# Products of a tile of ones on TensorE ahead of and behind the transposes of the second FFN's input

## The chip, the cores and the metric

The kernel runs on all eight cores of one Trainium2 chip, in two dies of four. Each core computes two tiles of 128 tokens of the result; there is no traffic between cores. The metric is the device time of one execution on the slowest core, in microseconds. Before the change three runs took 357.04, 360.44 and 356.52 us; their median is 357.04.

## What is computed

The reference is a network of two layers on hidden states of 4 x 512 x 256, with a layer norm behind each of four parts:

```
x = layernorm(x + attention0(x))   # 16 heads, low-rank q and kv, rotary part
x = layernorm(x + ffn0(x))         # silu(up) * gate, ternary weights
x = layernorm(x + attention1(x))   # differential attention, causal, 16 heads
x = layernorm(x + ffn1(x))         # below
```

The second FFN, ahead of which the change lies, has weights of 256 x 1024 (gate, up) and 1024 x 256 (down), reduced to three values per group of 64:

```
gu = einsum('bsd,hd->bsh', x, wq_gu);  gate, up = split(gu)
h  = silu(gate) * up
hn = h * rsqrt(mean(h * h) + eps)
return einsum('bsh,dh->bsd', hn, wq_p)
```

## The kernel before

Each engine has an instruction stream of its own, written out by hand in the order in which it runs; semaphores tie them together. TensorE's stream (line 904 on) starts with 22 products of `ones`, a tile of 128 x 128 ones in float32 that GpSimd has just set; they write the first 128 columns of bank 7 of the accumulators `ps`, and nothing reads them. Then come the low-rank projections, the first attention, the first FFN, the second attention (`scores1`, `transposes1`, `pv1`, `otrans1`, `oproj1`), and the second FFN.

Around the change the order of the work is this. Attention 1 ends with `oproj1(PAIRS1 - 1)` on TensorE: eight records from `wo` and `oT` (a float32 product is two records in the trace). VectorE adds it to the core's own two tiles `yo` (`y_added1`, L1832) and takes the statistics (`stats`, L477 and L481), GpSimd computes the inverse deviation (`rstd_of`, L487 to L492), ScalarE normalises the first tile (`normalize`, L499) and VectorE the second (L505). `transposed` (L515) waits for both and has TensorE transpose the four blocks of 128 x 128 into bank 0. ScalarE copies them as float16 to `fxh` (L520), and VectorE takes the remainder `fxl` (L524).

`ffn_pe` then runs four steps of up and gate (`up_gate`), each 16 products of weights `wug`, eight with `fxh` and eight with `fxl`, all 128 x 256. Step t uses the bank pair (2, 0 or 6) of a ring of three, so the fourth waits for `h` of the first. Behind each step ScalarE computes a sigmoid (L648), VectorE two products (L664, L670), ScalarE a copy `fhh` and a square, GpSimd the remainder `fhl` (L570; the last one VectorE). `down` (16 products a step in two banks) runs three steps behind; ahead of the last one TensorE sums the squares with two columns of `ones` (16 records), from which ScalarE and GpSimd make the factor `frms` (L657, L582). VectorE adds the result (L695), and a last normalisation and a store follow. All matmuls but the transposes go through the helper `mm`, so they have the line L907.

Of the kernel before, what the change touches and what calls it, by code (L numbers as in the profile page):

```python
# [25 lines left out]
P = 128  # L26
# [5 lines left out]
NH0, QL, KVL, DN, DR, DV = 16, 192, 64, 128, 64, 128  # L32
LORA = QL + KVL + DR
UNREAD_PRODUCTS = 22
NG = 4
HG0 = NH0 // NG
DE = 1024
# [8 lines left out]
GROUP = 64  # L46
QUARTER = 3 * NC * DE // NG
PIECE = QUARTER // 3
# [4 lines left out]
UNITS = 2 * TB  # L53
UNITS0 = NG * UNITS
QUADS0 = UNITS0 // 4
# [13 lines left out]

UNITS1 = NG * 2 * OWN  # L70
PAIRS1 = UNITS1 // 2
# [9 lines left out]
COLBLOCKS_AT1 = (-7, -6, -5, -5)  # L81
PIECES = 3 * NG
PIECES_AT1 = (-5, -3, -1, 1, 3, 5, 7, 9, 11, 13, 15, 16)
# [63 lines left out]
def prep0(n, at):  # L147
# [4 lines left out]
    g, rest = divmod(n - at, UNITS)  # L152
    return g + 2 if rest == 0 and (2 if at < 2 else 1) <= g + 2 < NG else None

# [50 lines left out]
def build(nc, ins, out):  # L205
    ctx = ExitStack()
    with ctx:
# [4 lines left out]
        def sb(region, name, shape, dt):  # L212
            size = 2 if dt in (F16, BF16) else 4
            n = size
            for x in shape[1:]:
                n *= x
            at = where[region]
            where[region] = at + (n + 31) // 32 * 32
            return nc.alloc_sbuf_tensor_at(name, list(shape), dt, offset=at)
# [10 lines left out]
        ones = sb("common", "ones", [P, P], F32)  # L230
# [130 lines left out]
        ps = ctx.enter_context(nc.psum_tensor("ps", [P, 8, 512], F32))  # L361
# [145 lines left out]
        def half_bank(bank):  # L507
            return ps[:, bank, :].rearrange("p (c n) -> p c n", c=NC)

        def transposed(pe, f, w, hf, bank):  # L510
            tiles = f.y[:, f.halves[hf], :]
            pe.wait_ge(f.norm[w], 2 * hf + 2)
            for c in range(NC):
                for i in range(2):
                    last = nc.tensor.transpose(half_bank(bank)[:, c, bass.ts(i, P)], tiles[:, i, bass.ts(c, P)], ident[:])  # L515
            last.then_inc(f.xt[w], 1)
# [105 lines left out]
        def ffn_pe(pe, mm, f, hook=nothing):  # L622
            for t in range(f.steps + f.ring):
                if t < f.steps:
                    up_gate(pe, mm, f, t)
                if f.rms and t == f.steps + f.ring - 1:
                    square_sums(pe, mm, f)
                if t >= f.ring:
                    down(pe, mm, f, t - f.ring)
                hook(t)  # L630
# [274 lines left out]
        def _(pe):  # L905
            def mm(o, l, rr, start, stop):
                return nc.tensor.matmul(o, l, rr, start=start, stop=stop)  # L907
# [5 lines left out]
                return mm(o, ll_, rh, False, stop)  # L913

            pe.wait_ge(s_cst, 1)
            for _ in range(UNREAD_PRODUCTS):
                mm(ps[:, 7, 0:P], ones[:], ones[:], True, True)
            pe.wait_ge(s_ll, 1)
            for t in range(TB):  # L920
                pe.wait_ge(s_xl, 2 * t // TB + 1)
# [347 lines left out]
            oproj1(PAIRS1 - 1)  # L1269

            transposed(pe, f1, PRE, 0, PRE_BANK[0])
            pe.wait_ge(a1.ffw, PIECES)
            ffn_pe(pe, mm, f1)

# [703 lines left out]
```

## Time and profile before

| | us |
|---|---|
| median of three runs | 357.04 |
| profiled execution | 356.9 |
| span of its slowest core (core 4) | 355.1 |
| spans of the eight cores | 352.1 to 355.1 |
| TensorE busy | 306.2 (86% of the span) |
| VectorE, ScalarE, GpSimd busy | 226.6, 195.2, 191.2 |

The span runs from a core's first instruction to its last. Busy time says how long an engine worked, not that the kernel waited for it; which of them holds up the end is told by the chain of waits, followed back from the last instruction.
### The profile page before, as it was taken

Reading aid. Unit: us, or ns where it says so; the run is one execution under the profiler, and the core shown is the slowest. Engines: PE = TensorE matmul, PEld = TensorE weight load, DVE = VectorE, ACT = ScalarE, POOL = GpSimd, SP = SyncE. Lnnn points to the kernel's source line nnn. Section 1 sums busy time; section 2 is a strip of 40 time slices with the busy share of each in tenths; the row PEclk is TensorE's granted clock in tenths of the full one; section 3 lists DMA queues with packets and bytes.
Section 4 is the critical chain, followed back from the end, with each engine's and each line's share of the span. In section 5 each row is a group of like instructions: output and inputs, shape, how many; then the busy total and the mean of one; then the engine's idle time right before and its main releaser. Section 6 shows DMA issues by size and latency. Waiting matters only on the chain.

```text
span 355.1 us, 5941 instructions; the slowest of 8 cores (352.1 to 355.1 us)
## 1 busy us (share of the span) xinstructions
PE 306.2 (86%) x2122; PEld 254.7 (72%) x2122; DVE 226.6 (64%) x384; ACT 195.2 (55%) x474; POOL 191.2 (54%) x194
## 2 busy tenths in 40 slices
PE   8699438999999999999789785779999999885792
PEld 8676326788788787787678765568888888764582
DVE  1547473348788677344487798578868677673272
ACT  3245155974657547444456656275776747863360
POOL 0200880866376495993146536655877637883042
PEclk9858888999999999999999897699999999999695
DMA  6942896610101100004461410112100101000000
GB/s 171 257 120 48 224 313 214 195 32 0 31 2 30 31 3 0 2 0 154 206 162 56 104 38 30 59 30 62 60 2 0 61 0 60 2 2 0 2 0 30
DMA packets 13757, 24.78 MB, mean 70 GB/s; under 512 B 1952, under 2 KB 8992, under 8 KB 13600
## 3 DMA queue, kind: packets, MB, share of 16 engines
q1 hardware_dynamic: 13728, 24.40, 23.1%
q8 instruction: 17, 0.28, 0.3%
q14 instruction: 12, 0.10, 0.1%
HBM read 22.04 MB, written 0.26 MB: 63 GB/s over the span
## 4 chain that ended last, share of the span: by engine, by line
PE 42%; DVE 9%; POOL 4%; ACT 4%; issue 3%; POOLq 0%; DVEq 0%; ACTq 0%
PE ps L907 38%; PE ps L1015 1%; PE ps L1182 1%; PE ps L515 1%; PE ps L1204 1%; DVE ql L1819 1%; POOL fhl L570 1%; DVE yo L1832 1%; ACT fsig L648 1%; DVE bnst L477 1%; POOL rstd L490 1%; DVE fs L1839 1%; DVE w1l L1724 1%; DVE p L1801 0%; POOL wug L717 0%
## 5 line engine op out<-in xcount | busy, mean ns | idle before, releaser
L1614 DVE TENSOR_REDUCE negm<-ps 128x2 f32<-128x1024 f32 (+3 forms) x32 | 26.3, 822 | 31.0 <-PE ps L907 30.9
L1321 ACT ACTIVATE E<-ps,negm 128x512 f32<-128x512 f32 (+3 forms) x64 | 33.2, 530 | 7.7 <-DVE negm L1614 7.3
L907 PE MATMUL ps<-kTh,qh 128*128 128x256 f32 (+2 forms) x64 | 25.0, 390 | 12.3 <-DVE ql L1667 11.0
L832 POOL TENSOR_TENSOR ql<-qf,qh 128x1024 fp32r<-128x1024 f32 x6 | 14.3, 2387 | 36.9 <-ACT qh L1340 36.9
L822 POOL TENSOR_TENSOR swp<-swp,sinq 64x1024 f32<-64x1024 f32 x7 | 16.6, 2370 | 22.2 <-DMA swp<-qf 21.8
L907 PEld LDWEIGHTS ps<-kTh,qh 128*128 128x128 f32 x64 | 12.5, 195 | 18.4 <-issue 17.0
L907 PE MATMUL ps<-pT,c 128*64 128x128 f32 x320 | 24.0, 280 | 0.9 <-DVE oT L1635 0.9
L711 POOL TENSOR_TENSOR fm<-fm,fs 128x512 bf16<-128x512 bf16 x10 | 11.6, 1160 | 23.6 <-DVE fm L1841 23.6
L907 PE MATMUL ps<-v,pT 128*128 128x256 f32 x96 | 23.4, 380 | 0.0
L1015 PE MATMUL ps<-ident,E 128*128 128x128 f32 x160 | 23.2, 276 | 0.0
L907 PEld LDWEIGHTS ps<-pT,c 128*64 128x64 f32 x320 | 17.3, 136 | 7.2 <-issue 7.1
L570 POOL TENSOR_TENSOR fhl<-fhf,fhh 128x512 fp32r<-128x512 f32 x10 | 12.8, 1276 | 17.5 <-ACT fhh L635 17.5
L907 PE MATMUL ps<-kTl,qh 128*128 128x256 f32 (+2 forms) x64 | 21.6, 338 | 0.0
L907 PE MATMUL ps<-kTh,ql 128*128 128x256 f32 (+2 forms) x64 | 21.6, 338 | 0.0
L1349 ACT ACTIVATE pT<-ps 128x512 f32<-128x512 f32 (+1 forms) x16 | 8.8, 547 | 21.4 <-PE ps L1015 21.4
L1437 ACT ACTIVATE E<-ps,negm 128x256 f32<-128x256 f32 (+1 forms) x32 | 18.5, 594 | 1.3 <-DVE negm L1786 1.2
L1330 ACT ACTIVATE qf<-ps 128x512 f32<-128x512 f32 x16 | 9.6, 598 | 17.0 <-PE ps L907 17.0
L1015 PEld LDWEIGHTS ps<-ident,E 128*128 128x128 f32 x160 | 18.0, 143 | 0.4 <-issue 0.3
L907 PEld LDWEIGHTS ps<-v,pT 128*128 128x128 f32 x96 | 17.1, 191 | 1.7
L823 POOL TENSOR_TENSOR qf<-qf,cosq 64x1024 f32<-64x1024 f32 x7 | 18.0, 2568 | 0.0
L826 POOL TENSOR_TENSOR qf<-qf,swp 64x1024 f32<-64x1024 f32 x7 | 17.3, 2471 | 0.5
L1786 DVE TENSOR_REDUCE negm<-ps 128x2 f32<-128x512 f32 (+1 forms) x16 | 15.3, 954 | 3.5 <-PE ps L907 3.2
(252 smaller groups left out, 1011.6 us busy)
## 6 DMA issues: line engine op xcount, KB each, us to landing
raw<-in_w1qkv SPq DMA_DIRECT2D x16, 256.0 KB, 3.3
wraw<-in_ffn SPq DMA_DIRECT2D x3, 1024.0 KB, 10.2
wraw<-in_ffn SPq DMA_DIRECT2D x1, 3072.0 KB, 12.1
rawqn<-in_w0qn SPq DMA_DIRECT2D x4, 512.0 KB, 4.6
rawo<-in_w0o SPq DMA_DIRECT2D x4, 512.0 KB, 5.6
swp<-qf SPq DMA_DIRECT2D x16, 128.0 KB, 2.3
wo<-in_w1o SPq DMA_DIRECT2D x4, 512.0 KB, 4.4
rawpe<-in_w0pe SPq DMA_DIRECT2D x4, 256.0 KB, 4.2
```

Of the source, the lines that this page charges most:

```text
L570: op.tensor_tensor(hidden(fhl, t), wide(fhf[:, t % 2]), r(hidden(fhh, t)), ALU.subtract).then_inc(f.hl, 1)
L711: op.tensor_tensor(fm_, fm_, fs_, ALU.mult).then_inc(s_fwp, 1)
L822: nc.gpsimd.tensor_tensor(w_, w_, sinq[64:128, :].unsqueeze(1).broadcast_to([64, 2, S]), ALU.mult).then_inc(s_rope_mul, 1)
L823: nc.gpsimd.tensor_tensor(q_[64:128], q_[64:128], cosq[64:128, :].unsqueeze(1).broadcast_to([64, 2, S]), ALU.mult).then_inc(s_rope_mul, 1)
L826: nc.gpsimd.tensor_tensor(q_[64:128], q_[64:128], w_, ALU.add).then_inc(s_rope_out, 1)
L832: nc.gpsimd.tensor_tensor(ql0[:, at[0], at[1]], q_, r(qh0[:, at[0], at[1]]), ALU.subtract).then_inc(a0.projlo, 1)
L907: return nc.tensor.matmul(o, l, rr, start=start, stop=stop)
L1015: last = nc.tensor.transpose(o[:, bass.ts(k, P)], E0[:, n % 2, j, bass.ts(k, P)], ident[:])
L1321: last = nc.scalar.activation(E0[:, n % 2, j, 0:kw(i)], o[:, 0:kw(i)], ACT.Exp, bias=negm[:, n % 4, j:j + 1], accum_out=lsum[:, n % 8, j:j ...
L1437: last = nc.scalar.activation(E1[slot][:, j], o[:, 0:WIDTH1[slot]], ACT.Exp, bias=negm[:, n % 4, j:j + 1], accum_out=lsum[:, n % 8, j:j + 1])
L1614: nc.vector.tensor_reduce(negm[:, n % 4, :], o[:, :, 0:kw(unit0(n)[1])], axis=AX.X, op=ALU.max, negate=True).then_inc(a0.negmax, 1)
L1786: nc.vector.tensor_reduce(negm[:, n % 4, :], o[:, :, 0:WIDTH1[slot]], axis=AX.X, op=ALU.max, negate=True).then_inc(a1.negmax, 1)
```

## The change

A helper `unread(count)` issues `count` products of `ones` with `ones` into the first 128 columns of bank 7. The 22 at the start of the kernel now go through it. 17 more are issued behind the last output projection and ahead of the four transposes, with no wait of their own, and four more directly behind the transposes, ahead of the FFN's wait for its weights and for `fxh`. Nothing reads what they write; the FFN's third step later starts new sums in that bank. No other engine's stream changes.

```diff
+UNREAD_BESIDE_NORM = 17
+UNREAD_BESIDE_HIGH = 4
...
+            def unread(count):
+
+                for _ in range(count):
+                    mm(ps[:, 7, 0:P], ones[:], ones[:], True, True)
+
             pe.wait_ge(s_cst, 1)
-            for _ in range(UNREAD_PRODUCTS):
-                mm(ps[:, 7, 0:P], ones[:], ones[:], True, True)
+            unread(UNREAD_PRODUCTS)
...
+            unread(UNREAD_BESIDE_NORM)
             transposed(pe, f1, PRE, 0, PRE_BANK[0])
+            unread(UNREAD_BESIDE_HIGH)
             pe.wait_ge(a1.ffw, PIECES)
             ffn_pe(pe, mm, f1)
```

## Rows read from the trace of the kernel before

**Rows 1.** Spans and mean granted clock of the cores.

```profile
core 0: 354.9 us, clock 0.920
core 4: 355.1 us, clock 0.926
```

**Rows 2.** Chain that ended last, core 4: start us, us, what.

```profile
325.95 0.88 DVE yo L1832 x2
...
331.82 9.48 PE ps L907 x64
...
342.52 1.29 POOL fhl L570
...
343.86 4.63 PE ps L907 x32
```

**Rows 3.** Busy time and granted clock by stretch, core 4.

```profile
core 4: us, PE busy (x) PEld busy (x) DVE busy (x) ACT busy (x) POOL busy (x), PEclk, DMA share, GB/s
320.00:325.87 5.87, 4.92 (x24) 3.80 (x22) 1.15 (x3) 2.64 (x7) 2.52 (x10) 1.00 0.00 0
325.87:329.93 4.06, 0.00 (x0) 0.00 (x1) 2.28 (x9) 0.60 (x1) 1.18 (x4) 0.98 0.00 0
322.33:323.86 1.53, 0.60 (x6) 0.36 (x4) 0.88 (x2) 1.17 (x4) 0.87 (x4) 1.00 0.00 0
329.93:331.82 1.89, 1.12 (x4) 0.74 (x5) 0.11 (x1) 0.72 (x2) 0.00 (x0) 0.50 0.00 0
331.82:336.60 4.78, 4.78 (x23) 3.33 (x24) 1.12 (x2) 1.76 (x2) 0.00 (x0) 0.50 0.02 3
336.70:343.14 6.44, 6.44 (x58) 5.88 (x56) 5.03 (x8) 4.82 (x9) 3.18 (x3) 1.00 0.00 0
343.86:346.61 2.75, 2.75 (x24) 2.75 (x25) 1.37 (x3) 1.16 (x2) 0.00 (x0) 1.00 0.00 0
346.61:348.49 1.88, 1.86 (x10) 1.57 (x9) 0.00 (x0) 0.26 (x1) 0.69 (x1) 0.56 0.00 0
```

**Rows 4.** TensorE's instructions in order of time, core 4: start us, us, what.

```profile
318.41 0.63 PE L1204 MATMUL ps<-ident,osb 128*128 128x128 f32 x4 [0.62 <-DVE yo L1832]
...
329.93 1.12 PE L515 MATMUL ps<-ident,yo 128*128 128x128 f32 x4 [4.08 <-ACT yo L499]
331.82 1.86 PE L907 MATMUL ps<-fxh,wug 128*128 128x256 f16 x8 [0.78 <-ACT fxh L520]
333.48 1.91 PE L907 MATMUL ps<-fxl,wug 128*128 128x256 f16 x8
...
339.38 1.04 PE L907 MATMUL ps<-fxh,wug 128*128 128x256 f16 x8
340.25 1.04 PE L907 MATMUL ps<-fxl,wug 128*128 128x256 f16 x8
...
345.72 1.03 PE L907 MATMUL ps<-ones,ft 128*128 128x2 f32 x8
```

**Rows 5.** The products of ones at the kernel's start, core 4, in two stretches.

```profile
0.98 4.75 PE L907 MATMUL ps<-ones 128*128 128x128 f32 x21 [0.98 <-POOL epsc L799]
...
5.79 2.40 PE L907 MATMUL ps<-ones 128*128 128x128 f32 x20
```

**Rows 6.** TensorE's instructions in order of time, core 0.

```profile
331.43 1.86 PE L907 MATMUL ps<-fxh,wug 128*128 128x256 f16 x8 [0.78 <-ACT fxh L520]
...
339.61 1.04 PE L907 MATMUL ps<-fxl,wug 128*128 128x256 f16 x8
```

**Rows 7.** VectorE's, ScalarE's and GpSimd's instructions, core 4.

```profile
322.59 0.88 DVE L1832 SCALAR_TENSOR_TENSOR yo<-ps,rfin,yo 128x256 f32<-128x256 f32 x2 [2.32 <-PE ps L907]
331.71 0.69 DVE L524 TENSOR_TENSOR fxl<-ps,fxh 128x512 f16<-128x512 f32 x1 [2.02 <-ACT fxh L520]
336.79 0.69 DVE L670 TENSOR_TENSOR fhf<-ps,ft 128x512 f32<-128x512 f32 x1
...
335.43 0.60 ACT L648 ACTIVATE fsig<-ps 128x512 f32<-128x512 f32 x1 [2.45 <-PE ps L907]
...
347.13 0.69 POOL L582 TENSOR_TENSOR frms<-frms,mhalf 128x2 f32<-128x2 f32 x1 [3.33 <-ACT frms L657]
```

## The prediction

> **What bounds the kernel now.** I read the spans of the cores first: core 4 is the slowest with 355.1 us, core 0 follows 0.2 us behind [rows 1]. The profiled execution took 356.9 us, so 1.8 us lie outside the span; it stands 0.1 us under the median of 357.04. Then I read the chain of waits of core 4 over the last 32 us, where the change sits. The reader should see that nothing there overlaps: the last output projection of the attention, the last addition to the stream, the statistics and the normalisation, four transposes, the copy of the transposed tiles, and 64 products of the second FFN's up and gate without a break between them [rows 2]. Behind these the chain goes through one step on ScalarE and GpSimd and ends with 32 matmul records on TensorE [rows 2]. So whatever shortens the TensorE pieces after the normalisation shortens the kernel one for one.
>
> Next the granted clock in those stretches [rows 3]. TensorE is idle from 325.87 to 329.93 while VectorE, GpSimd and ScalarE normalise. The clock, 2.4 GHz until then, falls to 1.2 GHz at the end of that gap (0.98 as a mean over it), stays at 0.50 over the transposes and the first 4.78 us of the FFN, and is back at 1.00 from 336.7 on. It falls once more at the very end: 1.00 over the products of down step 2 and the sums of squares, 0.56 over the last eight records. The price is in the timeline of TensorE [rows 4]: eight products with fxh take 1.86 us at the start and eight with fxl 1.04 us at the end; start to start that is 1.66 against 0.87 us.
>
> **The change, part by part.**
>
> *Seventeen products before the transposes.* They wait for nothing and stand in TensorE's queue right behind the last output projection, so they start when that has issued, about 325.65 (its eight records end at 325.87, and the last 0.2 us is drain). A product of ones is two records: 22 of them at the kernel's start are about 44. There the first 21 records take 4.75 us, the last 20 take 2.40 us [rows 5]: less about 0.2 us of drain that is 0.216 us and 0.110 us a record, 0.43 us a product at the low clock and 0.22 at the high one. At the high clock 17 products take 3.7 us and have issued by 329.3, which is 0.6 us before the transposes are released at 329.93. Queued behind them are the transposes alone, and these wait for the normalisation longer. Cost: nothing, covered by the wait for `yo`; it would be seen only if products ran late by more than 0.6 us.
>
> *What the products disturb meanwhile.* They write bank 7, which no engine reads at that time. The additions on VectorE that read the other banks take 0.88 us both beside a busy TensorE (322.59, [rows 7]) and beside an idle one (325.95, [rows 2]). I put contention at zero; its ends are zero and, by the spread of such rows, a tenth of a microsecond.
>
> *The transposes.* At the low clock four take 1.12 us [rows 4], in a warm stretch, also after a wait, 0.63 us (318.41, [rows 4]). Saved: 0.5 us. The copy to fxh and its 0.78 us to the first product don't change.
>
> *Four products behind the transposes.* They issue from 329.93 + 4 x 0.11 = 330.4 to 331.25 at the high clock (4 x 0.22 = 0.9 us). The FFN's first product is released at 331.82 - 0.5 = 331.3. So they just fit. Cost zero; if the clock were low, 4 x 0.43 = 1.7 us, of which some 0.9 would stick out.
>
> *The 64 products.* From the start of the first group at 331.82 to that of the last at 340.25 are 8.43 us for 56 products [rows 4]. At the pace of the warm groups (0.87 us for eight) they would be 7 x 0.875 = 6.1 us. Saved: 2.3 us on core 4. On core 0 the same stretch is 331.43 to 339.61 = 8.18 us [rows 6], so 2.05 us: its clock rose 0.3 us sooner after its start. Does another engine become the bound? The second operand, fxl, is ready 0.7 us after fxh (331.71 + 0.69 against fxh's end at 331.69), and eight products with fxh take 0.87 us, so it comes in time by 0.1 to 0.2. The table load of 1.28 us sits behind the copy of fxh on ScalarE and is over 1.3 us after it; the first sigmoid is needed only after 16 products, 1.9 us after it. The fourth step waits for h of step 0, which comes 2.05 us after the start of the first sigmoid (335.43 to 336.79 + 0.69, [rows 7]); the third step's products alone plus the second's fill 3.5 us. From the second step on TensorE ran at the high clock before too, so ScalarE, VectorE and GpSimd keep the pace they had and all simply stand earlier.
>
> *The end.* From the release by fhl (342.52 + 1.29) on, the last stretch is 4.63 us for 32 records [rows 2]: 2.75 at the high clock, 1.88 mostly at the low one. Whether and where the clock falls here again I can't place: on core 0 the rise came 0.3 us sooner after the start of the products than on core 4, so the moments of change aren't tied to the products, and this stretch now lies 2.8 us earlier. The best case: it doesn't fall, and the last eight records need about 1.1 instead of 1.88 us. Then the inverse root on GpSimd, which ends at 347.82 [rows 7], binds before the addition at 348.5, so 0.65 us are saved, not 0.8. The worst case: it falls in the middle of the 16 sums of squares (1.03 us for eight at the high clock, [rows 4]), and 0.6 us are added. I take zero.
>
> **Sum**, slowest core: 0.5 + 2.3 + 0 = 2.8 us on core 4; core 0 saves 0.5 + 2.05 = 2.55 and ends level with it at 352.3 us. 356.9 - 2.8 = 354.1 for a profiled execution, 354.2 against the median. With the ends of the last stretch 353.4 to 354.9.
>
> **Rivals.**
>
> 1. *The clock holds to the end.* As forecast, and the last stretch stays at 2.4 GHz too: 2.8 + 0.65 = 3.45 us, 353.6. For it: the move forward brings the dense products closer to the sums. Against: in the trace the clock fell there, and the cores lie differently to each other (start of the FFN at 331.82 and 331.43, [rows 4, 6]), so it would have to hold on each of the slow ones, as the slowest counts.
>
> 2. *The clock falls all the same.* Between the 17th product (329.3) and the first of the four (330.4) TensorE has 0.6 us of nothing and 0.45 us of transposes. If that is enough for it to fall, the transposes take their old time, the four products take 1.7 us and the FFN starts at 329.93 + 0.87 + 1.7 = 332.5, 0.7 us late: 357.7. But the queue is then full from there on, where before it had gaps (0.78 us) and the clock may rise sooner; the first products then win back up to 2 us: 355.7. I put this case at 356.7. Against it: from 322.33 to 323.86 TensorE had 0.60 us of transposes and 0.93 us of nothing, 1.5 us in all, and the clock stayed at 1.00 [rows 3].
> The Trainium skill (TensorE: Matmul & The Clock Gate, Part 4: PE-mode transpose) says that transposes don't count as work for the clock gate; by that rule the whole 1.05 us here would be a pause, and the time would be this rival's. The row just named shows a longer such stretch that the clock outlived.
>
> 3. *The products run at the low clock: slower.* The place is TensorE's queue ahead of the transposes. Each product at the low clock costs 0.22 us more, so with 0.6 us in hand it decides from the third such product on. If all 17 are slow they end at 325.65 + 7.3 = 332.95, then 0.87 us of transposes and 1.7 us of products: the FFN starts at 335.5, 3.7 us late, and with a clock that rises no sooner after it than before this is 360.7. For it: at the kernel's start the products did run slowly for 4.75 us [rows 5]. Against: there the engine had done nothing before, here the engine was busy for 4.92 of the 5.87 us ahead of the gap, all at 1.00 [rows 3].
>
> 4. *The change doesn't do what it says.* If products of ones did nothing for the clock, the time would be 356.9 or, with the four at the low clock, 357.7. Against: nothing but such products ran before 5.79, and the records' pace doubled [rows 5]. This goes with rival 2.
>
> **Numbers.** A difference of 1%, 3.6 us, is about what a measurement of this kernel can tell from none. Chances: forecast 0.62, rival 1 0.16, rivals 2 and 4 together 0.15, rival 3 0.07. Faster by over 1% means under 353.5: half of rival 1, and some of the forecast by the scatter of the runs (356.52 to 357.04 for two of three): 0.22. Slower by over 1% means over 360.6: rival 3 at its worst and whatever I have not seen: 0.06. Within 1%: 0.72. The range goes from 352.8, rival 1 with scatter, to 356.9, past the middle of rival 2. It leaves out a tail of rival 2 and rival 3.
>
> **What would show it.** In the profile after: 34 more records with ones between the last output projection and L515, ended before the normalisation of `yo`; a granted clock of 1.00 from there over the transposes to the last up and gate product; L515 x4 at 0.6 us; 64 products in 7.1 us instead of 9.48; the chain the same in its links. A clock of 0.50 anywhere between 329 and 338 makes it rival 2. A wait of ScalarE for L515 that ends later than before makes it rival 3. If the clock is right and the time isn't, look at the last 32 records first: their length is the term I could bound but not place.

## The result, and the profile after

Seven runs of the changed kernel took 354.51 us (median, 353.58 to 355.24) against 357.23 for the kernel before in the same comparison: ratio 0.9909, interval 0.9881 to 0.9937. The change saves 2.7 us or 0.9%. A second comparison gave 0.9898 (0.987 to 0.9926). Both intervals lie below 1.

The spans of the profiled execution say who is slowest. It is core 7 now:

```profile
core 0: 351.7 us, clock 0.940
...
core 7: 353.4 us, clock 0.933
```

Its chain of waits over the end (start us, us, what) has the same links as before [rows 2], with the products of ones in it between the transposes and the FFN:

```profile
326.37 0.88 DVE yo L1840 x2
...
330.35 0.66 PE ps L517 x4
331.01 7.94 PE ps L909 x72
...
340.17 1.30 POOL fhl L572
...
341.50 5.20 PE ps L909 x32
...
346.80 0.88 DVE yo L697 x2
```

The four transposes take 0.66 instead of 1.12 us. What follows them, now eight records of ones and the 64 products together, takes 7.94 us, where 64 products took 9.48. The last 32 records take 5.20 us: longer than the 4.63 of before. TensorE's timeline of the same core shows where the products lie (to be read beside [rows 4]):

```profile
324.28 1.99 PE L909 MATMUL ps<-wo,oT 128*128 128x256 f32 x8 [0.93 <-ACT oT L1493]
326.11 3.96 PE L909 MATMUL ps<-ones 128*128 128x128 f32 x34
330.35 0.66 PE L517 MATMUL ps<-ident,yo 128*128 128x128 f32 x4 [0.28 <-ACT yo L501]
330.85 1.06 PE L909 MATMUL ps<-ones 128*128 128x128 f32 x8
331.79 1.03 PE L909 MATMUL ps<-fxh,wug 128*128 128x256 f16 x8
...
337.90 1.04 PE L909 MATMUL ps<-fxl,wug 128*128 128x256 f16 x8
```

The 17 products end 0.28 us before the transposes are released; the wait was 4.08 us [rows 4]. From the first group of the FFN to the last there are 6.11 us instead of 8.43. The busy time and granted clock by stretch confirm the cause (compare [rows 3]; the columns are the same):

```profile
326.11:330.07 3.96, 3.96 (x35) 3.76 (x33) 2.24 (x9) 0.38 (x1) 1.19 (x4) 1.00 0.02 4
330.07:331.79 1.72, 1.44 (x13) 1.40 (x14) 0.16 (x2) 0.95 (x3) 0.00 (x0) 1.00 0.00 0
331.79:338.94 7.15, 7.15 (x67) 6.44 (x67) 4.39 (x7) 5.02 (x8) 1.80 (x2) 1.00 0.00 0
341.46:343.90 2.44, 2.40 (x21) 2.40 (x21) 1.41 (x3) 1.15 (x2) 0.00 (x0) 0.99 0.03 7
343.90:346.80 2.90, 2.79 (x13) 2.50 (x12) 0.00 (x0) 0.26 (x1) 0.69 (x1) 0.50 0.00 0
```

The clock is 1.00 where it was 0.50, up to the middle of the sums of squares; there it falls and stays at 0.50 for the last 2.9 us. On core 0 the same stretch looks like this:

```profile
341.09:342.20 1.11, 1.05 (x8) 1.05 (x9) 1.01 (x3) 0.93 (x2) 0.01 (x1) 1.00 0.00 0
342.20:343.83 1.63, 1.63 (x18) 1.63 (x16) 0.42 (x1) 0.22 (x1) 0.00 (x0) 1.00 0.04 10
343.83:345.20 1.37, 1.26 (x10) 1.06 (x10) 0.00 (x1) 0.26 (x1) 0.69 (x1) 1.00 0.00 0
```

It doesn't fall before the last addition. From the release by fhl to that addition core 0 needs 4.11 us and core 7 needs 5.34; core 4 before needed 348.58 - 343.81 = 4.77 (the release by [rows 2], the addition in the same chain):

```profile
348.58 0.88 DVE yo L695 x2
```

**One measure for all that follows.** The time from the start of the four transposes to the last addition of the FFN (L695 before, L697 after) holds everything that the change is meant to move, and every profile gives it eight times. Before it was 18.48 to 18.66 us. After, it is 15.20 to 15.22 on cores 0, 1, 4 and 6, where the clock holds to the end, and 16.08 to 16.45 on cores 2, 3, 5 and 7, where it falls. The account of the profiled executions: this stretch saves 18.65 - 16.45 = 2.20 us on the slowest core, the slowest core reached it 0.42 us later (330.35 against 329.93), and 0.08 us more follow it. 2.20 - 0.42 - 0.08 = 1.70 us, and the spans are 355.1 and 353.4. As a mean over the eight cores the stretch went from 18.61 to 15.72 us, 2.9 us less.

Four of the runs below (two columns, nine products, 26 products, and the first with products at the kernel's start) fell on a chip where the kernel before took 373.9 us and the first three of them 370.4 to 375.3, as on several cores the granted clock was 0.81 over long stretches ahead of the one read here and cost them 15 us, while the fourth took 354.15 us and had no such core; of all four the stretch alone is read, not the time.

### The profile page after: what moved, and what is told of

Same layout as the page of the kernel before. It is cut to its first block, busy times and chain, and to the rows that moved or that the text cites. A ratio compares the mean times of both kernels' runs of the same rounds, so it can differ in the third digit from the quotient of the medians.

```text
span 353.4 us, 6025 instructions; the slowest of 8 cores (349.5 to 353.4 us)
## 1 busy us (share of the span) xinstructions
PE 310.0 (88%) x2164; PEld 259.0 (73%) x2164; DVE 225.2 (64%) x384; ACT 195.2 (55%) x474; POOL 191.1 (54%) x194
## 4 chain that ended last, share of the span: by engine, by line
PE 43%; DVE 9%; POOL 4%; ACT 3%; issue 2%; POOLq 0%; DVEq 0%; ACTq 0%
PE ps L909 39%; PE ps L1021 1%; PE ps L1188 1%; PE ps L517 1%; PE ps L1210 1%; DVE ql L1827 1%; POOL fhl L572 1%; DVE yo L1840 1%; DVE bnst L479 1%; POOL rstd L492 1%; DVE fs L1847 1%; DVE w1l L1732 1%; DVE p L1809 0%; POOL wug L719 0%; DVE fm L713 0%
```

## The experiments

**The 17 alone.**

```diff
             transposed(pe, f1, PRE, 0, PRE_BANK[0])
-            unread(UNREAD_BESIDE_HIGH)
```

> The 17 products stay, the four behind the transposes are left out. Theory (the pause of 4 us is what lets the clock fall; a shorter one doesn't): TensorE then has 0.3 to 0.6 us of nothing, four transposes and 0.8 us of nothing ahead of the FFN, and the clock stays at 2.4 GHz on all cores; from the start of the transposes to the last addition of the FFN 15.2 to 16.4 us as in the changed kernel, against 18.6 before; time about 354.5. Rival (the four products are needed, as transposes and pauses together let the clock fall): 64 products from the low clock on at least some cores, 17 to 18 us, time 356 to 357.

Ratio 0.9925 (0.9894 to 0.9955), and in the stretch 15.19 to 15.22 us on four cores and 16.40 to 16.47 on the other four: the changed kernel's two values. TensorE's timeline on core 2:

```profile
331.68 0.66 PE L517 MATMUL ps<-ident,yo 128*128 128x128 f32 x4 [0.28 <-ACT yo L501]
333.11 1.03 PE L909 MATMUL ps<-fxh,wug 128*128 128x256 f16 x8 [0.78 <-ACT fxh L522]
```

Busy time and granted clock by stretch:

```profile
327.60:331.68 4.08, 3.80 (x35) 3.61 (x34) 2.28 (x9) 0.60 (x1) 1.19 (x4) 1.00 0.01 4
331.68:333.11 1.43, 0.66 (x4) 0.44 (x5) 0.11 (x1) 0.72 (x2) 0.00 (x0) 1.00 0.00 0
```

The first product comes 1.43 us after the first transpose, as with the four. They neither cost anything nor bring anything beside the 17 that this run could show. The rival falls: 0.28 us of nothing, the transposes and 0.78 us of nothing don't let the clock go.

**The four alone.**

```diff
-            unread(UNREAD_BESIDE_NORM)
             transposed(pe, f1, PRE, 0, PRE_BANK[0])
```

> The four products stay, the 17 ahead of the transposes are left out. Theory: the clock falls in the pause of 4 us as before; the four run at 0.43 us each and push the FFN's start back by 0.9 us; the clock rises at the same moment or one step sooner. From the transposes to the last addition 17 to 19.5 us, time 356 to 358. Rival (a little work ahead of the FFN is enough): 15.2 to 16.4 us, time 354.5.

This one missed what I expected, of the stretch (17 to 19.5 us) as of the time, and hit neither that nor the rival. The ratio is 0.9952 (0.9923 to 0.9982), 355.57 us, and the stretch took 16.51 to 16.80 us on all eight cores, 1.7 to 2.1 less than before. On core 0:

```profile
328.14 1.12 PE L517 MATMUL ps<-ident,yo 128*128 128x128 f32 x4 [4.08 <-ACT yo L501]
329.05 1.92 PE L909 MATMUL ps<-ones 128*128 128x128 f32 x8
330.76 1.23 PE L909 MATMUL ps<-fxh,wug 128*128 128x256 f16 x8
331.82 1.04 PE L909 MATMUL ps<-fxl,wug 128*128 128x256 f16 x8
```

Busy time and granted clock by stretch:

```profile
328.14:330.76 2.62, 2.62 (x13) 2.56 (x14) 0.69 (x1) 1.45 (x2) 0.00 (x0) 0.50 0.00 0
330.76:331.82 1.06, 1.06 (x9) 0.89 (x8) 0.00 (x0) 0.43 (x1) 0.00 (x0) 0.82 0.06 15
331.82:338.00 6.18, 6.18 (x59) 5.56 (x57) 3.71 (x6) 3.84 (x7) 1.70 (x2) 1.00 0.00 0
...
343.00:344.72 1.72, 1.61 (x13) 1.41 (x13) 0.00 (x0) 0.26 (x1) 0.70 (x1) 1.00 0.00 0
```

The clock fell in the 4.08 us as before, and the four products ran slowly and pushed the FFN back: 2.62 us from the transposes to the first product instead of 1.89. But the engine was busy for all of these 2.62 us, where before it had worked 1.12 of 1.89 [rows 3], and the clock was back at 1.00 before 331.82, less than four microseconds after the fall, where it had stayed low from 329.9 to 336.7. The 56 products to the last group took 6.30 us here. And the end held the clock on every core (4.10 to 4.12 us from the release to the addition). So filling the short pause alone is worth 1.7 to 2.1 us in the stretch, filling the long one alone 2.0 to 3.5 us (15.19 to 16.47 us against 18.48 to 18.66). In the changed kernel both are filled, and the second then brings nothing.

**Two columns instead of 128.**

```diff
-                    mm(ps[:, 7, 0:P], ones[:], ones[:], True, True)
+                    mm(ps[:, 7, 0:width], ones[:], ones[:, 0:width], True, True)
...
-            unread(UNREAD_BESIDE_NORM)
+            unread(UNREAD_BESIDE_NORM, 2)
...
-            unread(UNREAD_BESIDE_HIGH)
+            unread(UNREAD_BESIDE_HIGH, 2)
```

> The changed kernel, but each of the 17 and 4 products takes two columns of ones instead of 128; as many records and weight loads stand in the same places, some 0.1 us each. Theory (it is the array's work that holds the clock, and narrow products do little of it, as at the end of the kernel): the clock falls ahead of the transposes, and from their start to the last addition it takes 17 to 18.7 us, time 356 to 358. Rival (that TensorE executes anything is enough): 15.2 to 16.4 us, time 354.5.

TensorE's timeline on core 0:

```profile
326.13 3.85 PE L909 MATMUL ps<-ones 128*128 128x2 f32 x34
330.37 1.11 PE L517 MATMUL ps<-ident,yo 128*128 128x128 f32 x4 [0.39 <-ACT yo L501]
...
332.85 1.87 PE L909 MATMUL ps<-fxh,wug 128*128 128x256 f16 x8
```

Busy time and granted clock by stretch:

```profile
326.29:329.90 3.61, 3.61 (x35) 3.61 (x33) 2.05 (x9) 0.18 (x1) 1.19 (x4) 1.00 0.02 5
330.37:332.85 2.48, 2.48 (x13) 2.48 (x13) 0.69 (x1) 1.31 (x2) 0.00 (x0) 0.50 0.00 0
332.85:337.20 4.35, 4.35 (x23) 3.09 (x24) 0.11 (x1) 1.17 (x2) 0.00 (x0) 0.51 0.00 0
```

As many records, as many weight loads, as long (3.85 against 3.96 us), and the profile shows TensorE as fully busy. The clock fell all the same, on all eight cores, and the stretch took 19.19 to 19.93 us, more than before the change. Being busy in the profile isn't what holds the clock: the same records with 128 columns held it, with two they didn't. Widths between were not tried. This is also the first hint at the end of the kernel, where 16 such narrow records are the sums of squares.

**Nine instead of 17.**

```diff
-UNREAD_BESIDE_NORM = 17
+UNREAD_BESIDE_NORM = 9
```

> Nine products instead of 17 ahead of the transposes, the four behind them as they are: TensorE works 1.9 us and then waits 2.1 us. Theory (the clock outlives shorter pauses; it stayed over 1.5 us of them before): it holds on all cores, 15.2 to 16.4 us from the transposes to the last addition, time 354.5. Rival (the whole wait has to be filled): it falls on some cores, 16.5 to 18.6 us there.

TensorE's timeline on core 3:

```profile
325.48 2.17 PE L909 MATMUL ps<-ones 128*128 128x128 f32 x18
329.72 0.66 PE L517 MATMUL ps<-ident,yo 128*128 128x128 f32 x4 [2.07 <-ACT yo L501]
```

Busy time and granted clock by stretch:

```profile
327.65:329.72 2.07, 0.00 (x1) 0.00 (x0) 0.45 (x2) 0.60 (x1) 1.19 (x4) 1.00 0.00 0
329.72:331.15 1.43, 1.43 (x12) 1.38 (x13) 0.11 (x1) 0.72 (x2) 0.00 (x0) 1.00 0.00 0
```

The clock outlived 2.07 us of nothing on all eight cores. The stretch is 15.20 to 15.22 us on seven and 16.43 on one. The rival, that the whole wait must be filled, falls; 17 is more than is needed.

**26 instead of 17.**

```diff
-UNREAD_BESIDE_NORM = 17
+UNREAD_BESIDE_NORM = 26
```

> 26 products instead of 17. At 0.216 us each they issue for 5.6 us, 1.3 us longer than the 4.3 us that TensorE otherwise waits for the normalisation. Theory (17 are free, what is over is paid in full): from the end of the last output projection to the start of the transposes 5.4 instead of 4.1 us on every core, then 15.2 to 16.4 us as in the changed kernel; time 1.3 us above the changed kernel, 355.8. Rival (contention or queueing makes each product cost something): the 17 would have shown it too, more than 1.3 us here.

TensorE's timeline on core 0:

```profile
323.22 5.97 PE L909 MATMUL ps<-ones 128*128 128x128 f32 x52
329.03 0.60 PE L517 MATMUL ps<-ident,yo 128*128 128x128 f32 x4
```

From the end of the last output projection to the transposes 5.65 us on all eight cores (4.08 before and with 17), so 1.57 us late where I expected 1.3: a product takes 0.223 us (52 records in 5.81 us, 323.22 to 329.03), not 0.216, which makes 0.2 us of the difference. Then 15.13 to 15.16 us on all eight cores. What exceeds the wait is paid in full, and what fits is free: with 17 the transposes start exactly 4.08 us after the projection, as without any.

**Wide sums of squares**, to find what lets the clock fall at the end. ScalarE's reading of the sums follows to their new places; the lines shown leave that out.

```diff
-                        last = mm(ps[:, 0, 2 * i:2 * i + 2], ..., ones[:, 0:2], first, end)
+                        last = mm(ps[:, 0, bass.ts(i, P)], ..., ones[:], first, end)
```

> The changed kernel, and the 16 sums of squares ahead of the last down step are taken with 128 columns of ones instead of two. Theory (the clock falls at the end on some cores because these 1.7 us of records keep the array nearly idle): the clock holds to the last product on all eight cores, 15.2 to 15.3 us from the transposes to the last addition on each of them, time 353.4 to 353.8 (the slowest core had 16.45). Rival (the wait for fhl ahead of the stretch does it): some cores stay at 16.1 to 16.5, time 354.5. A second rival: 128 columns cost time themselves, 16 x 0.1 us on every core, time 355.

> The changed kernel with wide sums of squares again. Theory: every core 15.25 us from the transposes to the last addition; 0.3 to 1.2 us below the changed kernel, as its slowest core had the long end or not; 0.988 of the time before. Rival: not distinguishable, 0.991.

TensorE's timeline in the first of the two, core 3:

```profile
343.33 1.05 PE L909 MATMUL ps<-ones,fsq 128*128 128x128 f32 x8
344.22 1.06 PE L909 MATMUL ps<-ones,ft 128*128 128x128 f32 x8
345.03 0.36 PE L909 MATMUL ps<-wdn,fhh 128*128 128x256 f32 x1
```

in the changed kernel, core 0:

```profile
342.20 0.95 PE L909 MATMUL ps<-ones,fsq 128*128 128x2 f32 x8
...
343.91 0.36 PE L909 MATMUL ps<-wdn,fhh 128*128 128x256 f32 x1
```

and by stretch, core 3 of the first again:

```profile
344.00:346.40 2.40, 2.23 (x20) 2.02 (x18) 0.02 (x1) 0.26 (x1) 0.69 (x1) 1.00 0.04 7
```

15.24 to 15.28 us on every core, in both executions that were profiled: the clock held to the last product sixteen times out of sixteen, where the changed kernel held it four times out of eight in each of its two. From the first sum to the product behind the last one it is 1.70 us with wide sums and 1.71 with narrow ones (343.33 to 345.03, 342.20 to 343.91). Both rivals fall: the wait for fhl, which is unchanged, isn't enough to let the clock fall, and the width costs 0.04 us in the whole stretch.

Narrow sums aren't enough either. They stand unchanged in the runs with the four alone, with nine and with 26, and there the clock held to the last addition on 8, 7 and 8 of the eight cores. Over all profiles the release to the addition takes 4.09 to 4.13 us on 35 of 64 cores with narrow sums, and 4.14 to 4.17 on all 40 with wide ones. So the wide sums take the fall away, but what decides between two cores with narrow ones stays open.

In time the wide sums can't be told apart from the narrow ones, and the 353.4 to 353.8 us expected were missed: 354.31 us, 0.9889 (0.982 to 0.9958), and 354.27 us, 0.9905 (0.9868 to 0.9941), against 0.9898 for the changed kernel beside the second; in the second the rival came true. The slowest core isn't slowest for its end alone, as the next but one experiment shows.

**Wide sums in the kernel before.** The same edit without the products.

> The kernel before with nothing but the 16 sums of squares widened to 128 columns. Theory: the start of the FFN is slow as before, the end holds the clock: from the transposes to the last addition 18.63 - 0.65 = 18.0 us on every core, time 356.5. Rival: 18.6 us, time 357.2.

17.84 to 18.09 us in the stretch, against 18.48 to 18.66: 0.5 to 0.8 us less on each of the eight cores, 0.69 in the mean, where I had 0.65. The clock held on all of them, where before it fell on all of them; core 4, up to the last addition:

```profile
345.00:346.79 1.79, 1.63 (x15) 1.42 (x13) 0.01 (x1) 0.26 (x1) 0.69 (x1) 1.00 0.00 0
```

In time 0.9998 (0.9954 to 1.0043), not resolved: in the profiled execution core 7 reached the stretch at 334.09, four microseconds behind the next, and set the time.

**The same means at the start of the kernel**, with the wide sums. TensorE waits there for the latents to be normalised; the 13 products go into bank 6, which is free then.

```diff
             fold_q(0, 7)
+            unread(13, 6)
             pe.wait_ge(s_first, 5 * 16)
```

> The changed kernel with the wide sums of squares, and 13 more unread products (into bank 6) at the start, where TensorE waits 3 us for the latents to be normalised and the clock falls at 16 us. Theory carried over: the clock stays at 2.4 GHz there, the transposes, folds and first projections run in half the time, and what of it isn't swallowed by the wait for the rotary halves (4.95 us on TensorE) shortens the kernel: 1 to 3 us below the kernel with wide sums, time 351 to 353. Rival: the start is bound by the transfers and by VectorE, the time stays at 353.5 to 354.3.

> Wide sums and 13 unread products more at the start, on a chip where the times before are near 357. The theory carried over gives another 1 to 3 us: 351 to 353, 0.982 to 0.987 of the time before. Rival (the start is bound elsewhere): as with wide sums alone, 0.988.

The first of the two took 354.15 us, on the chip where nothing else is compared by time; why it came out some 20 us below the kernel before there is not shown. The second: 353.27 us, 0.9866 (0.9832 to 0.99) of the time before; beside it the changed kernel stood at 0.9898 and the one with wide sums at 0.9905. It is clearly faster than the kernel before; that it beats the changed one is likely, but the intervals overlap, and the ratio lies too near the rival's 0.988 to decide between the two by time. The cores speak for it: they reach the transposes of the FFN at 325.88 to 328.87 us, with wide sums alone at 328.56 to 330.57. TensorE at the start, core 6:

```profile
13.90 3.12 PE L909 MATMUL ps<-ones 128*128 128x128 f32 x26
17.20 0.30 PE L955 MATMUL ps<-ident,qn 128*128 128x128 f32 x1 [0.18 <-issue]
...
35.54 0.77 PE L909 MATMUL ps<-kTh,qh 128*128 128x512 f32 x1 [4.88 <-DVE ql L1676]
```

The first transpose takes 0.30 us on all eight cores, where before it took 0.45 on five of them, and the first scores start at 35.12 to 35.80 us on all eight cores. Before they started at 36.2 to 36.9 on seven cores and at 40.20 on core 4, the slowest. Its projections show why (the kernel before, core 4, then core 0):

```profile
27.03 0.63 PE L907 MATMUL ps<-qT1h,wqh 128*128 128x512 f32 x1
...
24.58 0.39 PE L907 MATMUL ps<-qT1h,wqh 128*128 128x512 f32 x1
```

On core 4 the clock was still low in the first projections, on core 0 it had risen. In every other execution looked at for this, all without the 13 products, one to three cores start their scores past 39 us, not always the same ones. With the 13 none does. Most of them are among the slower, but not all: in the run with the 17 alone one has a span of 351.1 us, the second shortest. Much of the delay is also made good on the way: core 4 before starts its scores 3.26 us behind core 0 (40.20 against 36.94) and reaches the transposes of the FFN 0.39 us behind it.

The changed kernel was run once more beside these two:

> The changed kernel as it is, beside the two that follow, so that the three are compared on one chip. All theories: 0.991 of the time before, about 354.5, with both ends (4.1 and 5.0 to 5.4 us from the release by fhl to the last addition) among its cores.

0.9898 (0.987 to 0.9926), 354.45 us, and both ends among the cores again: 15.20 to 15.23 us on four, 16.32 to 16.46 on four.

## Why the prediction was right

The sum was 2.8 us, the measured difference 2.7. The mechanism was right, the closeness is in part luck: the stretch shortened by 3.43 us on core 4 (18.65 to 15.22) and by 2.19 on core 7 (18.64 to 16.45), and a zero for the end lies between the two. By its steps:

- *Seventeen products, free under the wait.* Right, and shown twice: the transposes start 4.08 us after the projection with them and without, and with 26 the surplus is paid. Their price was a little low, 0.223 us for 0.216: on core 7 the last issues at about 326.11 + 17 x 0.223 = 329.90, which is 0.45 us before the transposes, where I had 0.6.
- *No contention.* Right: the same 4.08 us cover the addition, the statistics and the normalisation on three engines.
- *Transposes 0.5 us.* Measured: the first product starts 1.43 us after them, not 1.89, so 0.46.
- *Four products just fit.* Right as to cost. That they might be needed, which rival 2 took up, was wrong: without them all is the same.
- *The 64 products 2.3 us.* Right: 6.11 us on every core for 8.43 on core 4 and 8.18 on core 0.
- *No other engine becomes the bound.* Right: from the start of the last group to the release by fhl 3.56 us before (340.25 to 343.81) and 3.57 after (337.90 to 341.47). That TensorE ran at the high clock from the second step on before was not exact: 23 records from 331.82 to 336.60 were slow [rows 3], and a step is 16, so the first half of the second step was slow too.
- *The end, taken at zero.* This is the term that was off. Both of my ends came at once: 4.10 to 4.13 us on four cores (4.11 is 0.66 below core 4 before, I had 0.65) and up to 5.34 (0.57 above, I had 0.6). The slowest core of the profiled execution had the bad one. What I lacked was one half of the cause, and [rows 3, 4] held it: the 16 sums between two dense groups are 128x2, and without them the fall doesn't occur. Why it occurs with them on some cores only is not shown.
- *The slowest core.* I took cores 4 and 0 to stay slowest. Which core is slowest changes with the execution: in the first three of the changed kernel it was 7, 4 and 2. In the profiled one core 7 came to the change 0.42 us later than core 4 had. Core 4 before had lost time in its first 40 us; core 0 started its scores with the others (36.94), and where it fell behind was not looked for. The median hides this, a single profile doesn't.

Of the rivals, the first (the clock holds to the end) was true on half of the cores, which, as I had written, doesn't help while the slowest isn't one of them. Rival 2's mechanism, a fall in the short pauses, didn't occur. Its price was tried with the four alone: the FFN's start 0.73 us late as I had worked out (0.7), but then over 2 us won back by the early rise and 0.7 more by the end, 355.57 us where my lowest for that case was 355.7. Rival 3, slow products, had against it that the clock is still high when they start, and so it was on each core. Rival 4, that such products do nothing for the clock, falls with the 17 alone: nothing else was added, and over the transposes and the 64 products the clock held on eight cores of eight, where before it fell on all. With two columns instead of 128 it would have been true.

The Trainium skill (TensorE: Matmul & The Clock Gate, Part 4: PE-mode transpose) says that transposes don't count as work for the clock gate. The runs fit that rule without proving it: with nine products the pause of 2.07 us, and in the run with the 17 alone the pauses on both sides of the transposes, were outlived, and no run here has transposes alone for longer.

## What to carry to other kernels

Where TensorE waits for a normalisation between two dense stages, look at the granted clock behind the wait. If it is at half, issue products that nobody reads into a free bank ahead of the wait, count them by the row of such a product at the high clock so that they end inside the wait, and try half as many: here nine did what 17 did, in the one execution that was profiled. Make them wide, for narrow ones look just as busy in the profile and don't hold the clock. The same holds for real work: a reduction by a two-column matmul between dense groups can cost the products behind it their clock, and 128 columns cost 0.04 us more here.

A gain of 1 us on every core can be read from eight cores of one profile in the stretch that it touches where the time of the kernel doesn't show it.

## What the runs showed that I had not expected

- 34 records of 128x2 in 3.85 us, TensorE 3.61 of 3.61 us busy, and the clock fell as if it had been idle.
- Four slow products behind the transposes, 1.7 us of work at 1.2 GHz, brought the clock back sooner on every core: by stretches of half a microsecond it was back 2.9 to 3.6 us after the start of the transposes, before 6.2 to 7.1.
- One to three of eight cores start their scores 2 to 4 us late, in the profile before because the projections ran at the low clock on that core. At the transposes of the FFN the cores still lie up to 2.9 us apart (327.07 to 329.93 before). That spread covers what a change of 0.7 us at the end brings.
- Nine, 26 or only the four products left the end of the kernel fast on 7 or 8 cores of eight, the 17 on four, with the same narrow sums. No run here explains it.
